# Score products, turns and state products of a Mamba and expert kernel in twos behind every fourth projection unit

**Profile.** One profiled execution on the slowest core, in us unless ns is written; L12 is line 12 of the kernel. 1 busy time (PEld: TensorE's weight loads), 2 busy tenths in 40 slices (PEclk: granted clock), 3 DMA queues, 4 the chain that ended last, 5 costly groups with the idle time before them and its releaser, 6 DMA issues. The chain is left out here.

```text
span 1567.0 us, 31286 instructions
## 1 busy us (share of the span) xinstructions
PE 1452.9 (93%) x10240; PEld 1198.8 (77%) x10240; DVE 1192.7 (76%) x2814; ACT 709.6 (45%) x1388; POOL 475.5 (30%) x477
## 2 busy tenths in 40 slices
PE   5799999999999999999989999999999999788996
PEld 4578788877888888788777878787888877667674
DVE  6769797878888797879787979697978775555664
ACT  4545454545545454545444444454545452122231
POOL 1121313131313131212222131313131305257776
PEclk9799999999999999999999999999999997889998
DMA  4010303030111112120202030303030202588995
GB/s 155 1 55 1 109 1 109 1 101 11 59 51 57 55 42 68 37 75 23 87 17 95 3 107 2 109 1 109 2 108 1 82 1 88 159 278 279 303 310 183
DMA packets 78012, 130.60 MB, mean 83 GB/s; under 512 B 10685, under 2 KB 47040, under 8 KB 77698
## 3 DMA queue, kind: packets, MB, share of 16 engines
q1 hardware_dynamic: 58290, 75.42, 15.4%
q0 software_dynamic: 19536, 52.86, 9.4%
HBM read 75.40 MB, written 53.88 MB: 83 GB/s over the span
## 5 line engine op out<-in xcount | busy, mean ns | idle before, releaser
L1177 POOL DMA_INDIRECT row_dram<-xn_all,pos x128 | 126.7, 990 | 432.0 <-DVE pos L970 397.8
L818 DVE SCALAR_TENSOR_TENSOR xc<-yout,convs,xc 128x511 f32<-128x511 f32 (+2 forms) x192 | 143.6, 748 | 85.2 <-ACT xc L676 80.7
L818 DVE SCALAR_TENSOR_TENSOR xc<-proj,convs,xc 128x511 f32<-128x511 f32 (+2 forms) x192 | 143.7, 749 | 82.8 <-ACT xc L676 78.3
L502 PEld LDWEIGHTS level<-fac 64*128 64x128 f32 x1792 | 112.9, 193 | 55.5 <-issue 55.5
L1163 POOL TENSOR_SCALAR var_eps<-mv 128x8 f32<-128x8 f32 x16 | 7.5, 469 | 465.8 <-DVE mv L792 465.8
L1177 POOL DMA_INDIRECT row_dram<-res,pos_res x128 | 122.9, 960 | 63.5 <-issue 37.8
L502 PE MATMUL level<-fac 64*128 64x64 f32 x1792 | 128.5, 284 | 3.0 <-DVE gm L859 3.0
L436 PE MATMUL stage<-wx,xc 128*128 128x129 f32 x1024 | 120.2, 278 | 2.6 <-ACT xc L683 2.6
L436 PEld LDWEIGHTS stage<-wx,xc 128*128 128x128 f32 x1024 | 117.2, 193 | 4.8 <-issue 3.0
L658 ACT ACTIVATE fac<-stage,a_col 128x384 f32<-128x384 f32 x192 | 106.8, 586 | 28.8 <-PE stage L474 28.6
L859 DVE COPY_PREDICATED gm<-masks,level 128x512 f32<-128x512 uint8 x112 | 99.0, 884 | 15.5 <-PE level L502 15.3
(11 more groups left out here) (204 smaller groups left out, 3770.5 us busy)
## 6 DMA issues: line engine op xcount, KB each, us to landing
xn_all<-row_dram SPq DMA_DIRECT2D x72, 257.0 KB, 4.0
fac<-row_dram SPq DMA_DIRECT2D x64, 257.0 KB, 5.1
xn_all<-in_x SPq DMA_DIRECT2D x16, 1024.0 KB, 8.2
res<-in_x SPq DMA_DIRECT2D x16, 1024.0 KB, 5.7
row_dram<-xn_all,pos POOLq DMA_INDIRECT x128
row_dram<-res,pos_res POOLq DMA_INDIRECT x128
xc<-in_ew SPq DMA_DIRECT2D x1, 2048.0 KB, 10.9
out_x<-xn_all,pos POOLq DMA_INDIRECT x72, 4.3
```

Of the source, the lines that this page charges most:

```text
L502: ins = pe.matmul(level_bank[ab][:, j * P:j * P + P // 2], kq, right, start=True, stop=True)
L818: ins = dve.scalar_tensor_tensor(out_c[:, s:L], unit_bank[u % 4][:, 0:L - s], convs[:, c, DC - 1 - s:DC - s], out_c[:, s:L], ALU.mult, ALU ...
L1177: pool.indirect_dma_start(half_rows, bass.IndirectOffsetOnAxis(ap=at[pair.par][:, q:q + 1], axis=0), rows_sb[:, q, :], None).then_inc(sent ...
```

**Starting point.**

| What | Value |
|---|---|
| Median of 3 runs | 1566.9 us (1565.69 to 1568.6) |
| The profiled execution: its own time, its span | 1568.75 us, 1567.0 us |
| Granted TensorE clock, mean | 0.974 |
| TensorE matmuls (PE), busy | 1452.9 us, 93% of the span |
| TensorE weight loads (PEld), busy | 1198.8 us, 77% |
| VectorE (DVE), busy | 1192.7 us, 76% |
| ScalarE (ACT), busy | 709.6 us, 45% |
| GpSimd (POOL), busy | 475.5 us, 30% |

**Computes.**

```python
xn = _layernorm(x, axis=-1)
x = x + mamba(xn, W_in, conv_w, conv_b, W_x, A_log, D, W_out) + ffn(xn, gate_w, gate_b, expert_w, expert_b)

# mamba: DI = 512 inner channels, DS = 64 states, a causal convolution over 4 tokens
xz = einsum('bld,ed->ble', x, W_in);  x_in, z = split(xz, 2)
xc = silu(conv(x_in) + conv_b)
ssm = einsum('bld,ed->ble', xc, W_x)
Bm, Cm, dt = ssm[..., :DS], ssm[..., DS:2*DS], softplus(ssm[..., -1])
A = -exp(A_log)
# one token after the other:
h = exp(A * dt_t) * h + x_t * (B_t * dt_t)
y_t = h @ C_t
return einsum('bld,od->blo', (y + xc * D) * silu(z), W_out)

# ffn: every token goes to the expert with the largest gate
sel = argmax(softmax(xt @ gate_w + gate_b))
out = xt @ expert_w[sel] + expert_b[sel]
```

**Change tried.** The groups behind the projection units come behind units 0, 4, 8 and 12 in place of 0, 2, 4, ..., 12. Each of the first three holds two turns (or two state products) and two levels of scores, the last one state product and one level. The two levels of one group go to the two halves of each block's 128 columns, so the second does not wait for the mask of the first; the first waits for the masks of the group before. VectorE takes both masks of a group one after the other, each when both levels are there, and the two state carries behind the masks of units 8 and 12 in place of both at unit 14. The number of matmuls, copies and masks and their shapes stay as they are.

```diff
--- before.py
+++ after.py
@@ -38,9 +38,10 @@
 B_BC, B_LOGIT, B_CT, B_LGT, B_BT, B_EXP, B_RANK = 0, 3, 4, 5, 6, 7, 19
 C_TRA, C_SUF, C_TRB, C_STATE = 20, 24, 25, 29
 LEV = LEVELS
-SLOT = 2
-TURN_AT = {0: 0, 2: 1, 4: 2, 6: 3}
-STATE_AT = {8: 0, 10: 1, 12: 2}
+SLOT = 4
+TURN_AT = {0: (0, 1), 4: (2, 3)}
+STATE_AT = {8: (0, 1), 12: (2,)}
+LEVELS_AT = {0: (0, 1), 4: (2, 3), 8: (4, 5), 12: (6,)}
 YOUT = 2 * CD + 4
 SOFTPLUS = 14
 ROUTE = 12
@@ -491,15 +492,16 @@
             def scores(n, l):
 
                 after(pe, kq_ready, n.count(LEVELS, l + 1))
-                if l:
+                if l == 0:
+                    after(pe, yout_done, n.plus(-1).count(YOUT, YOUT))
+                elif l % 2 == 0:
                     after(pe, level_done, n.count(LEV, l))
-                else:
-                    after(pe, yout_done, n.plus(-1).count(YOUT, YOUT))
+                at = l % 2 * (P // 2)
                 for j in range(KB):
                     for ab in range(2):
                         kq = fac[ab * DS:(ab + 1) * DS, l, j * P:(j + 1) * P]
                         right = kq.rearrange("p (g t h) -> p g t h", t=2, h=1 << l)[:, :, 1, :]
-                        ins = pe.matmul(level_bank[ab][:, j * P:j * P + P // 2], kq, right, start=True, stop=True)
+                        ins = pe.matmul(level_bank[ab][:, j * P + at:j * P + at + P // 2], kq, right, start=True, stop=True)
                 ins.then_inc(level_full, 1)
 
             def turn_suffix(n):
@@ -572,12 +574,13 @@
                 for u in range(16):
                     if do_ab:
                         project(m, u)
-                    if do_cd and u in TURN_AT:
-                        turn_xc(n, 1, TURN_AT[u])
-                    if do_cd and u in STATE_AT:
-                        state_product(n, STATE_AT[u])
-                    if do_cd and u % SLOT == 0 and u // SLOT < LEVELS:
-                        scores(n, u // SLOT)
+                    if do_cd and u in LEVELS_AT:
+                        for j in TURN_AT.get(u, ()):
+                            turn_xc(n, 1, j)
+                        for j in STATE_AT.get(u, ()):
+                            state_product(n, j)
+                        for lv in LEVELS_AT[u]:
+                            scores(n, lv)
                 if do_cd:
                     product_y(n, 0, do_ab)
                 if do_ab:
@@ -704,11 +707,11 @@
                         for v in range(2 * CD):
                             if X_UNIT[v] == u - LAG:
                                 silu_x(m, v)
-                    if do_cd and u in TURN_AT:
-                        j = TURN_AT[u]
-                        staged(n, C_TRB + j, xct[:, 1, j, :], bank(n, C_TRB + j)[:, :])
-                    if do_cd and u in STATE_AT and STATE_AT[u] == 0:
-                        staged(n, C_STATE, state[:, 0, :], bank(n, C_STATE)[:, :])
+                    if do_cd:
+                        for j in TURN_AT.get(u, ()):
+                            staged(n, C_TRB + j, xct[:, 1, j, :], bank(n, C_TRB + j)[:, :])
+                        if 0 in STATE_AT.get(u, ()):
+                            staged(n, C_STATE, state[:, 0, :], bank(n, C_STATE)[:, :])
                 if do_ab:
                     for v in range(2 * CD):
                         if X_UNIT[v] > 15 - LAG:
@@ -847,7 +850,7 @@
                                          ALU.add).then_inc(stage_copied, 1)
 
             def mask_level(n, l):
-                after(dve, level_full, n.count(LEV, l + 1))
+                after(dve, level_full, n.count(LEV, min(l // 2 * 2 + 2, LEVELS)))
                 if l:
                     after(dve, level_done, n.count(LEV, l))
                 else:
@@ -858,7 +861,7 @@
                 right = gm[:, :, :].rearrange("p a (j g t h) -> p (a j) g t h", j=KB, t=2, h=h)[:, :, :, 1, :]
                 dve.copy_predicated(right, masks[:, l * w:(l + 1) * w].rearrange("p (g h) -> p g h", h=h).unsqueeze(1)
                                     .to_broadcast([P, 2 * KB, g, h]),
-                                    level_two[:, :, :].rearrange("p a (j r) -> p (a j) r", j=KB)[:, :, 0:w]
+                                    level_two[:, :, :].rearrange("p a (j r) -> p (a j) r", j=KB)[:, :, l % 2 * w:l % 2 * w + w]
                                     .rearrange("p k (g h) -> p k g h", h=h)).then_inc(level_done, 1)
 
             def gate_y(n, ab, c):
@@ -1001,10 +1004,13 @@
                 if do_ab:
                     low_part(m, 2), low_part(m, 3)
                 for u in range(16):
-                    if do_cd and u % SLOT == 1 and u // SLOT < LEVELS:
-                        mask_level(n, u // SLOT)
-                    if do_cd and u == 14:
-                        carry_state(n, 1), carry_state(n, 2)
+                    if do_cd and u % SLOT == 1:
+                        for lv in LEVELS_AT[u - 1]:
+                            mask_level(n, lv)
+                    if do_cd and u - 1 in STATE_AT:
+                        for j in STATE_AT[u - 1]:
+                            if j:
+                                carry_state(n, j)
                     if do_ab:
                         project(m, u)
                 if do_cd:
```

**Effect.** The edit saved 1.5% of the run time.

The changed kernel takes 1543.9 us (median of 4 runs, 1542.12 to 1547.99) against 1567.75 us before (now also of 4 runs): 0.9853 of the time, 95% interval 0.9838 to 0.9868. The profiled execution took 1543.12 us, its span is 1541.2 us, against 1567.0 us before.

What follows compares the result with a forecast made beforehand. The prediction took TensorE to bound the kernel where the change acts. 45 groups fewer at about 0.3 us each, about 13.5 us, with no new waits, gave 1553.5 us, range 1546 to 1563.5 us.

Steps and rivals of the forecast that it cites:

- That TensorE bounds the kernel here and that a saving there reaches the end: In the projections TensorE has no gaps; its waits elsewhere in a step shift with its work, so its gain reaches the end.
- That the price lies in switches at the ends of a group: Between projection units: 0.10 us lost on the way back, some 0.16 us out of scores, 0.05 to 0.10 us in turns.
- The saving of 0.3 us for each of 45 groups, 13.5 us: In 15 steps, three of seven groups between projection units go, each saving about 0.3 us: about 13.5 us.
- the unclear part of the turns: Of the 0.53 us that four turns take until the scores start, an estimated 0.05 to 0.10 us is a switch.
- The last step was put at nothing: The predicted saving counted groups in 15 steps only; the last step, without projections, had no term in the sum.
- No new waits: Two masks of 0.88 us and two convolutions end microseconds before the next scores want their columns, so no wait is added.
- The rival, a vector engine that holds the projections up: Masks waiting for both levels make a convolution late; projections wait about 0.5 us each step: 1574 us; slower had chance 0.08.

**Why the prediction was wrong in size and right in kind.**

The main cause of the 23.9 us is that the scores, whose matmuls use 64 of the array's 128 rows, come in four runs in place of seven between the projections, and so switch TensorE less often. Merged alone, with the projections broken as often as before, the scores took the stretch of the projections (from a step's first projection to its first output product) from 35.91 to 35.06 us in each of 15 steps, 0.85 of the 1.19 us that the whole change gives there; with the four larger groups kept, but levels and turns alternating, the stretch took 35.61 us. The rest of the 1.19 us, 0.34 us, comes from one state product, which joins another and no longer pays its own way in and out (0.35 us where it stood alone). A second cause is the last step, 6.8 us, of which TensorE's clock makes at least 4.1 us. So:

- **That TensorE bounds the kernel here and that a saving there reaches the end: right.** 17.9 us came out of the 15 stretches, and 1.4 us were given back between them. The prediction held that TensorE's waits elsewhere shift with its own work. They did, but for 1.3 of the 1.4 us: its idle time ahead of the output projection went from 5.3 to 6.6 us. It is 6.6 us also in both runs that changed the steps in another way, and 5.3 us in both that changed the last step alone.
- **That the price lies in switches at the ends of a group: right, and now split.** Out of a run of scores 0.15 us, from turns into scores 0.10 us, from state products into scores 0.15 us, from projections into state products 0.09 us, back into projections behind scores or a state product 0.11 us for the first matmul. Between turns and projections, both with the whole array, it is nothing: a turn alone took 0.90 us with the two projection starts around it, which is its own work and theirs. The Trainium skill, "TensorEngine Tiling (Array Packing)", section "Key Properties", says that a change of the tiling mode drains the array; the trace agrees, with 0.09 to 0.15 us at each change between 128x128, 128x64 and 64x128, though it shows the price and not the drain.
- **The saving of 0.3 us for each of 45 groups, 13.5 us: too small, the first step that failed.** It measured 0.40 us (1.19 us by three). The prediction read one group with a turn and took all seven to be like it, and shaded the unclear part of the turns down. Where state products stood, a group cost 0.14 us more, since they use half of the array's columns and so pay a switch at both of their own ends: 0.50 us went with that merged group and 0.36 us with each of the other two. This makes 17.9 in place of 13.5 us.
- **The last step was put at nothing: the second step that failed.** The sum went by the 15 steps with projections and gave no reason for leaving the last one out; it measured 6.8 us. In the step with scan products alone TensorE waited 2.23 us for the first mask, its clock then fell to 1.2 GHz (granted 0.66 over 28 us, 0.50 over 18 us of them), and levels that take 1.11 us took 1.97. In twos TensorE has more work between two waits, the granted clock is 0.92 and the stretch takes 20.9 in place of 27.8 us. With the changed order in that step alone the kernel took 1559.78 against 1569.88 us. That the clock is the main cause there, and not the number of rounds of score and mask, was shown by adding 27 useless matmuls, 6.3 us of work, to the old order: the stretch fell to 23.7 us and the time to 1561.65 us, with a clock of 1.00. That makes at least 4.1 of the 6.9 us the clock's; the other 2.8 us fit the added work. The Trainium skill, "TensorE: Matmul & The Clock Gate", section "What's actually happening", says that the clock is set by how busy the array has been; this run agrees. It does not explain the 18 us at the lower level in the old order, of which TensorE's records fill 17.27 us; why the clock stayed low there is open.
- **No new waits: right.** TensorE waited for masks 2.9 us in all against 3.0, after the change only in the last step. The rival, a vector engine that holds the projections up for 0.5 us in each step, did not show.

With both terms put right the sum is 1567.75 - 17.9 - 6.8 = 1543.1 us, against 1543.9 us measured. That closeness is partly luck: the start of the profiled execution was also shorter by 3.0 us, of which 1.3 us lie ahead of anything that the change touches, and 2.6 us were given back in the steps and in the expert tiles. Three executions whose programs do the same up to the first output product reach it at 119.9 us (the kernel before), 118.0 us (last step changed alone) and 118.5 us (matmuls added to the last step), so up to 1.9 of the 3.0 us can be chance; whether a part is the change's stays open.

**What to carry to other kernels.**

Small matmuls that use part of the array's rows or columns cost a switch at both ends of every run, here 0.09 to 0.15 us each; where they must be mixed into a stream of full ones, put them in longer runs, even at the price of a second PSUM region to hold two results. The break itself need not be avoided: a transpose with the whole array between two projections cost nothing beyond its own work here. Price each kind of break by its own rows, one for each shape that stands next to it, and multiply by how often that pair of neighbours occurs. And sum a change over the first and last passes of a pipeline as well: in this one's last pass, where the projections are missing, TensorE idled, the clock fell, and the new order was worth more there than the waits it took away.

**What was not expected of the hardware.**

Adding 6.3 us of useless matmuls to a stretch with waits made it 4.1 us shorter, since the granted clock went from 0.66 to 1.00. In the old order the clock stayed at 0.50 over 18.00 us, although TensorE's records fill 17.27 us of them. A turn put alone between two projections cost nothing beyond its own work, a state product 0.35 us. And the semaphore waits inside the projections, one or more ahead of each unit, cost nothing that can be seen where TensorE did not sit idle for them: 0.23 us from start to start with them and without.
